# Clearing a query stack on GpSimd in the constants' stage, and later waits for the first experts' additions

**Profiler page.** The page is one execution under the profiler, slowest core; times in us unless marked ns, Lnnn a source line. Parts: engine busy times, 40 slices in busy tenths (PEclk is TensorE's granted clock), DMA queues, the critical chain, the costliest instruction groups (busy, mean ns, idle before and its releaser), DMA issues. The chain is left out here.

```text
span 521.8 us, 15201 instructions; the slowest of 8 cores (512.3 to 521.8 us)
## 1 busy us (share of the span) xinstructions
PE 438.5 (84%) x5981; PEld 257.1 (49%) x5981; DVE 389.8 (75%) x853; ACT 336.7 (65%) x625; POOL 317.7 (61%) x311
## 2 busy tenths in 40 slices
PE   1567899989899987998857889899994888999975
PEld 1222455555556654555533666666683674434421
DVE  5825698888889977799847798888929769765674
ACT  3336587877678867686427889898974136555542
POOL 1114688878778867686712978787994000055686
PEclk9867799999999999899968999999997989999999
DMA  4276356555555566433000111111000100021120
GB/s 116 66 172 176 108 153 167 171 176 164 158 160 147 145 180 163 123 102 106 3 2 24 42 42 44 42 42 42 1 1 1 45 22 0 1 91 62 61 80 21
DMA packets 35915, 44.63 MB, mean 86 GB/s; under 512 B 5930, under 2 KB 27236, under 8 KB 35844
## 3 DMA queue, kind: packets, MB, share of 16 engines
q1 hardware_dynamic: 28388, 37.23, 24.3%
q10 hardware_dynamic: 7456, 6.43, 5.0%
HBM read 34.59 MB, written 9.05 MB: 84 GB/s over the span
## 5 line engine op out<-in xcount | busy, mean ns | idle before, releaser
L530 DVE TENSOR_REDUCE mx<-P 128x16 bf16<-128x1024 f32 x64 | 77.4, 1209 | 23.5 <-PE P L267 21.7
L899 POOL TENSOR_TENSOR HL<-HS,HH 128x1024 f16<-128x1024 f32 x36 | 81.3, 2262 | 17.1 <-ACT HH L864 15.9
L469 POOL TENSOR_TENSOR zh<-ES 128x512 f32<-128x512 f32 x64 | 82.0, 1282 | 10.8 <-ACT ES L404 10.6
L1480 POOL TENSOR_TENSOR f_hl<-f_ac,f_hh 128x512 f16<-128x512 f32 x32 | 40.7, 1289 | 61.3 <-ACT f_hh L1423 61.3
L404 ACT ACTIVATE ES<-P 128x1024 f32<-128x1024 f32 x64 | 65.5, 1023 | 10.0 <-PE P L277 8.9
L755 PE MATMUL P<-WH,HH 128*128 128x128 f16 x288 | 51.2, 223 | 8.1 <-DVE XT L1060 8.1
L862 ACT ACTIVATE HS<-P,WR 128x512 f32<-128x512 f32 x72 | 51.3, 712 | 6.2 <-PE P L739 6.0
L478 POOL TENSOR_TENSOR VV<-v,rz 128x256 f32<-128x256 f32 x64 | 39.7, 621 | 25.3 <-DVE rz L542 21.6
L864 ACT ACTIVATE HH<-P,WR 128x512 f16<-128x512 f32 x72 | 51.7, 718 | 0.0
L457 POOL TENSOR_TENSOR x<-xg,x 128x512 f16<-128x512 f32 x16 | 18.6, 1163 | 53.7 <-ACT x L351 49.2
L755 PE MATMUL P<-WL,HH 128*128 128x128 f16 x288 | 51.2, 223 | 0.0
(11 more groups left out here) (355 smaller groups left out, 1302.2 us busy)
## 6 DMA issues: line engine op xcount, KB each, us to landing
qk_scratch<-qk SPq DMA_DIRECT2D x32, 256.0 KB, 4.0
QM<-qk_scratch SPq DMA_DIRECT2D x192, 32.0 KB
KS<-qk_scratch ACTq DMA_DIRECT2D x48, 128.0 KB
WR<-in_experts SPq DMA_DIRECT2D x9, 514.5 KB, 3.5
xg<-in_xT SPq DMA_DIRECT2D x16, 256.0 KB, 4.7
cg<-in_ctxT SPq DMA_DIRECT2D x16, 256.0 KB, 4.9
spreadW<-comb_dram SPq DMA_DIRECT2D x26, 128.0 KB, 2.9
WR<-in_experts SPq DMA_DIRECT2D x8, 384.0 KB, 4.3
```

Source lines behind the costliest of these rows:

```text
L469: nc.gpsimd.tensor_tensor(zh[:, n % ZRING], e[:, :, 0:L // 2], e[:, :, L // 2:L], ALU.add).then_inc(halved, 1)
L530: nc.vector.tensor_reduce(mx[:, n % 2], S[n % 2].rearrange("p u (h l) -> p (u h) l", l=L), AX.X, ALU.max).then_inc(maxed, 1)
L899: nc.gpsimd.tensor_tensor(HL[:, n % 2, hs], HS[:, n % 2, hs], HH[:, n % 2, hs], ALU.subtract).then_inc(low_done, 1)
L1480: nc.gpsimd.tensor_tensor(hl[:, n % RH, :], product(n), hh[:, n % RH, :], ALU.subtract).then_inc(lo, 1)
```

**Old kernel.**

- median of three executions: 528.11 us (525.53, 554.9, 528.11)
- the profiled execution, its own time: 523.56 us
- its span on the slowest core (core 0): 521.8 us
- spans of the eight cores: 512.3 to 521.8 us
- busy: TensorE, VectorE, ScalarE, GpSimd: 438.5, 389.8, 336.7, 317.7 us
- the constants' stage: last instruction of GpSimd ends: 2.04 us
- the constants' stage: last instruction of VectorE ends: 9.56 us
- first low part of x by GpSimd: 11.85 us
- first experts: last addition of VectorE with its statistics ends: 412.3 us

**Computes.**

```python
x = x + tanh(g_xattn[0]) * xattn(layernorm(x), ctx, ctx)   # 16 heads of 8, softmax over the query axis (axis=1)
# first experts, on xf = layernorm(x)
scores = softmax(xf @ gate_weight.T).T                      # 8 experts
vals, idx = top_k(scores.reshape(-1), 2 * S)                # over all experts and tokens
gate = zeros((8, S)).at[idx // S, idx % S].add(vals)
h = gelu(einsum('sd,edf->esf', xf, W1) + b1)                # f = 512
y = einsum('esf,efd->esd', h, W2) + b2
x = x + tanh(g_ffn[0]) * (einsum('es,esd->sd', gate, y) + gelu(xf @ Ws1 + bs1) @ Ws2 + bs2)
# then a second attention by delays and 32 small experts, 6 per token
```

**Patch.** The buffer QM is allocated around the constants and the attention, GpSimd clears the first 6144 of its 8192 words in the constants' stage, behind its own constants, and VectorE only the rest at the start of the attention. In the first experts addition 11 moves from the list of slot 14 to that of slot 15, behind addition 15, and the biases wait for addition 10 in place of 11. LOWS_FIRST holds counts of halves now: before, addition 6 waited for both halves of slot 13 (28) and 7 for both of slot 15 (32). Now 5, 6, 7 and 8 wait for 29, 30, 31 and 32 halves, the two of slot 14 and the two of slot 15.

```diff
+CLEARED = 3 * QG * TG
...
-        QM = sb("QM", [96, 2, QG, HQ, TG], F16)
...
-            nc.vector.memset(QM[:].rearrange("p a b c d -> p (a b c d)").bitcast(I32), 0).then_inc(zeroed, 1)
+            nc.vector.memset(QM[:].rearrange("p a b c d -> p (a b c d)").bitcast(I32)[:, CLEARED:], 0).then_inc(zeroed, 1)
...
-        AHEAD = {1: [0], 2: [1], TURN + 1: [2, 3, 4, 5, 6], TURN + 2: [7, 8, 9, 14, 10, 11], TURN + 3: [15, 12, 13],
+        AHEAD = {1: [0], 2: [1], TURN + 1: [2, 3, 4, 5, 6], TURN + 2: [7, 8, 9, 14, 10], TURN + 3: [15, 11, 12, 13],
                  TURN + 4: [16], TURN + 5: [17]}
-        LOWS_FIRST = {6: TURN + 1, 7: TURN + 3}
+        LOWS_FIRST = {5: 2 * TURN + 5, 6: 2 * TURN + 6, 7: 2 * TURN + 7, 8: 2 * TURN + 8}
...
-                    dve.wait_ge(added, TPG * (ORDER.index(11) + 1))
+                    dve.wait_ge(added, TPG * (ORDER.index(10) + 1))
...
                     if m in LOWS_FIRST:
-                        dve.wait_ge(low_done, 2 * LOWS_FIRST[m] + 2)
+                        dve.wait_ge(low_done, LOWS_FIRST[m])
                     add(m)
...
+            nc.gpsimd.memset(QM[:].rearrange("p a b c d -> p (a b c d)").bitcast(I32)[:, 0:CLEARED], 0)
...
+                QM = early.enter_context(nc.sbuf_tensor("QM", [96, 2, QG, HQ, TG], F16))
```

More of the change, by code:

```diff
@@ L94, in own, with attention @@
     return 0 <= j < GO
-def attention(nc, sem, P, W, xg, cg, X, SC, STATS, WR, WH, WL, WFH, WFL, ins, scratch):
+def attention(nc, sem, P, W, xg, cg, QM, X, SC, STATS, WR, WH, WL, WFH, WFL, ins, scratch):
     with ExitStack() as ctx:
@@ L1736, in columns, with shared_constants @@
     return found, at
-def shared_constants(nc, sem, P, W, xg, cg, ins):
+def shared_constants(nc, sem, P, W, xg, cg, QM, ins):
     at_a, n_a = columns(LAID_A)
@@ L1898, in program @@
                 cg = early.enter_context(nc.sbuf_tensor("cg", [128, 2, TG], F32))
-                shared_constants(nc, sem, P, W, xg, cg, ins)
-                attention(nc, sem, P, W, xg, cg, X, SC, STATS, WR, WH, WL, WFH, WFL, ins, scratch.ap())
+                QM = early.enter_context(nc.sbuf_tensor("QM", [96, 2, QG, HQ, TG], F16))
+                shared_constants(nc, sem, P, W, xg, cg, QM, ins)
+                attention(nc, sem, P, W, xg, cg, QM, X, SC, STATS, WR, WH, WL, WFH, WFL, ins, scratch.ap())
             XH, XL = of_first("XH", [128, TO], F16), of_first("XL", [128, TO], F16)
```

**Effect.** Run time went down by 0.57%.

The changed kernel takes 522.34 us against 525.53 us, medians of 17 executions each. The ratio is 0.9943, with a 95% interval from 0.992 to 0.9966: about 3.0 us faster. The metric takes only the slowest core. The mean span of all eight cores is a steadier measure: it is 519.3 us for the kernel before (44 executions, run beside the experiments) and 514.8 us for the changed one (16). Executions in which one die ran at a lower clock are left out of all comparisons; for one experiment (addition 11 before 15) the profiled execution was such a one, and its stage lengths are those of the other die's four cores.

The account below looks back on a forecast made before the run. Two stretches were taken to matter: VectorE's clear before the first query block (2 us) and TensorE's wait for additions ending the first experts (1.5 us). 528.1 minus 3.5 gives 524.6; predicted 524.5 us, range 519 to 530.

Parts of the forecast that it names:

- The start: First query block: VectorE free 5.2 us sooner, wait ends at TensorE's 19.3 us, 3.4 us possible; 2 us taken.
- a cast of VectorE at the start of the constants: Cast at 2.51 us: if it waits for GpSimd's clear, constants end some 2.3 us later and 1.1 us is left.
- GpSimd's rate: Moved three quarters of the clear cost GpSimd about 5.2 us at VectorE's rate, 2.0 to 7.2 us, in idle time.
- The additions: End of first experts: 0.3 us if one passes per GpSimd half, 5 if the run passes GpSimd's gap; 1.5 taken.
- the additions of slot 14 would be done somewhat sooner: First experts: with the new waits addition 7 begins a half earlier and 14 is freed somewhat sooner; no separate size.
- TensorE's 7.5 us wait: End of the first experts: TensorE waits 7.5 us for VectorE's additions; 1.5 us taken as the gain there.
- The level: Whole kernel: 528.1 us before, minus 3.5, gives 524.6; predicted 524.5 us, within 2% at 0.92.
- The strongest counter-case: Start: clear holds VectorE's casts, at half VectorE's rate (10.3 us); constants end 7.5 us later, time 532; slower 0.03.

Follow-up runs that it names:

- addition 11 before 15: The whole change, but addition 11 stands before 15 again with the four new waits kept; ratio 0.9939 to the kernel before, mean span 515.2 ± 0.6 us.

**Why the prediction was right, and where it wasn't.**

**The main cause.** The kernel is faster because the first block of queries is scaled about 1.6 us sooner: with a GpSimd clear of three quarters of the query stack QM during the constants, VectorE's own clear in front of that scaling shrinks from 6.88 to 1.76 us. With this part alone the kernel's ratio to before was 0.9942, and the mean span of its eight cores fell by 2.8 ± 0.4 us of the 4.5 of the whole change. The additions' part (slots 5 to 8's additions wait for GpSimd's later halves, and slot 11's stands behind slot 15's) run alone gave 1.4 ± 0.4 us of mean span (ratio 0.9974, interval up to 1.0006).

**The start, right.** The prediction said that TensorE's result would set the scaling in place of VectorE's clear, 3.4 us sooner, and that a cast of VectorE at the start of the constants might be held by GpSimd's clear, which would leave 1.1. It was held: it took 4.77 us in place of 0.23 and ended with the clear. The constants ended 1.84 us later (2.3 were feared) and the first scaling came 1.64 us sooner. With a shorter clear of half the stack on GpSimd the cast took 3.06 us, the scaling came another 1.36 us sooner, and the mean span fell by 1.0 ± 0.5 us more, so the hold is what ate up half of the possible gain. The Trainium skill has the rule in "SBUF — State Buffer", section "Who interferes with whom": "**DVE in 2-port perf mode (`2×_2P`, `4×_2P`) contends with GpSimd.** Whoever issues first gets the shared pair for the whole instruction". By the same section a cast can run in such a mode, when its operands meet certain conditions. The trace agrees: the clear, which reads nothing, began at 1.98 us and the cast at 2.51, and the cast ended behind the clear, after 4.77 us. GpSimd's rate was sized well: 5.2 us forecast at VectorE's rate, 5.21 measured. The prediction took 2 us for the start: 2.8 ± 0.4 in mean span, of which the profiles place 1.7 to 1.9.

**The additions, right in size, incomplete in path.** The forecast was 1.5 us, as a middle between 0.3 (one addition for each half of GpSimd's low part throughout) and 5 (VectorE's whole run slips through GpSimd's gap); measured were 1.4 ± 0.4. Both happened in part. VectorE's idle time in front of the additions of slot 7 went from 10.25 to 2.03 us. In the run of 20 additions that follows, 4 were held for about 2.2 us each and 16 passed in the gap. In the whole stage 7 of 48 additions from SBUF were held in place of 4, and the 48 took 25.6 us in place of 20.4. Idle time less additions makes 3.0 us between these two cores, and 2.5 in the mean of all eight: the shorter stretch from the gates' product to the last statistics.

The prediction's step that the additions of slot 14 would be done somewhat sooner held: 25.1 us behind the gates' product on all cores, in place of 26.0 on four, 29.8 on three and 33.5 on the slowest, where they were what TensorE's 7.5 us wait was for. What it didn't name is slot 15. Seven of the eight cores before had TensorE waiting 2.8 to 5.1 us for 15's additions, done at 37.1 us; after, they are done at 32.2 us on six cores. This comes from the moved addition: with the old waits and the addition moved they were done at 32.3 us on five cores, with the new waits and the addition put back at 36.2 to 37.0.

**What the prediction left out.** It took TensorE's 7.5 us wait as the price to be won back. The wait (7.5 us on the slowest core before, 4.9 to 6.5 in total on the others) did go on six of the eight cores, but there TensorE's pause only moved: 3.8 us at the border of the two layers, waiting for VectorE's last additions. The granted clock then fell to 0.50 on the second layer's first matmuls, and no longer at the end of the experts, where VectorE has the longer work. The rest of the kernel behind the border grew from 110.2 to 112.2 us in the mean, and to 113 on those six cores. With 18 more unused matmuls at the border, which filled the pause to 0.9 us on two cores with the same stretch, the clock held at 1.00 through the border, and the rest was 109.4. So of 2.5 us won in the profile about 2.0 were given back in that one execution. In the three profiled kernels that have both the new waits and the moved addition and otherwise only differ in the clear, the stretch is 42.0 and the rest 111.5 us in the mean, against 44.5 and 110.35 in the two kernels with neither: 2.5 won, 1.15 given back, 1.4 left, which is what the mean spans say. The forecast of 1.5 had no term for this loss, so that it came so close is in part luck.

**Waits and moved addition apart.** With the addition moved and the old waits, the stretch fell by 1.8 us against the clear alone and the mean span not at all (516.6 and 516.4); putting the new waits in brought 1.8 ± 0.4 us. With the new waits and the addition put back, the mean span was 515.2 ± 0.6, against 514.8 for the whole change. So the waits are needed for the gain; what the moved addition adds to them is not resolved.

**The level.** The predicted 524.5 us was counted from 528.11, a median of three; over 17 executions the kernel before is at 525.53. The forecast difference, 3.6 us, is near the measured 3.0, and the range held the time. The strongest counter-case, a clear at half VectorE's rate, didn't come: 0.85 ns for each word on GpSimd, 0.84 on VectorE.

**What to carry to other kernels.**

Work moved to an idle engine isn't free when it holds another engine's instructions, as this clear held a cast for 4.77 us in place of 0.23. Look at the first casts beside it, and size the moved piece so that it ends when their data come anyway (here half the stack beat three quarters by 1.0 ± 0.5 us of mean span). When a wait is taken out of one stage, look where the waiting engine stands next: a TensorE pause moved to the border of two layers cost 3.6 us behind it. Judge changes below 1% by the spans of all cores and by stage lengths on many of them, not by the slowest core alone.

**What the runs showed of the hardware.**

- In the run of additions each side can shut the other out. When VectorE's 12 additions were under way, GpSimd's first half had to wait until they ended (it took 4.31 us in place of 2.13, and the pair at 373.07 us 6.39 in place of 4.26; with a run of 20 additions in the kernel before a pair took 8.50). When GpSimd's instructions run back to back, one addition gets through for each: four additions of 2.08 to 2.21 us, and then 16 in 4.3 us once GpSimd was idle.
- The granted clock fell to 0.5 in the experts with no pause of TensorE over 0.8 us in front: on core 7 after the change TensorE was busy for 13.22 of 14 us at 1.00 and then 7 us at 0.52, fully busy. It happens close to the 32 bias matmuls of 8 rows and of 1 row (377.6 to 382.4 us there), on seven of the eight cores of that execution, and on seven of the eight before the change; core 2 after and core 0 before run the same matmuls without it. Why was not tested.
- Where TensorE waits later goes with the length of this fall. In the three profiled kernels with both the new waits and the moved addition that only differ in the clear, 24 cores in all, the nine with 6.8 us of it pause 3.8 us at the border, the eight with 3.4 us wait 2.9 us for slot 15's additions and 1.3 to 1.7 at the border, and the seven without it wait 5.3 or 6.6 us for additions. No run set this fall by itself; but it comes first, and the three groups have no exception. So which core takes the loss at the border changes from execution to execution.
- How long the low clock lasts is not told by the pause. Behind the 3.8 us at the border it stayed for 13.7 us on six cores, but with the additions' part alone one core had only 6.8 us of it behind the same pause. Behind a pause of 2.9 us it stayed for 3.4 us in the experts (core 6 after) and for 13.7 us at the border (one core of the kernel with the old waits).
